# A graph network kernel: one spreading product per row in the softmax chain, and fewer semaphore waits

## The diff under test

Four edits. First, in steps 2 and 5 of the softmax chain VectorE copies the two scanned rows, now neighbours in one tile, into a dense row `lane_rows` of 128 elements each (heads by tiles, the 33rd column left out), and TensorE spreads each with one product of 128 lanes; before, each head had its own product of 32 lanes per row (8 products in step 2, 12 in step 5). The ratio is written spread over 32 elements per head. Second, waits that other waits imply are taken out of TensorE's and ScalarE's streams. Third, in pass one VectorE waits for a batch's turned scores and probabilities only at a batch's first group. Fourth, in pass two VectorE awaits a group's sums once, before the first tile's addition and for all four tiles, in place of once before tiles 0 and 2.

```diff
--- before.py
+++ after.py
@@ -188,11 +188,12 @@
         dst_lanes = sb("dst_lanes", [P, P + 2], I32)
         tile_max = sb("tile_max", [P, 2, H * HS])
         tile_sum = sb("tile_sum", [P, 2, H * HS])
-        sum_fw = sb("sum_fw", [P, H * HS])
-        sum_bw = sb("sum_bw", [P, H * HS + 2])
-        row_fw = sb("row_fw", [P, H * HS])
-        row_bw = sb("row_bw", [P, H * HS + 2])
+        sum_rows = sb("sum_rows", [P, 2 * H * HS + 8])
+        sum_fw, sum_bw = sum_rows[:, 0:H * HS], sum_rows[:, H * HS + 2:2 * H * HS + 4]
+        max_rows = sb("max_rows", [P, 2 * H * HS + 8])
+        row_fw, row_bw = max_rows[:, 0:H * HS], max_rows[:, H * HS + 2:2 * H * HS + 4]
         ends = sb("ends", [P, 2, 2, H * HS], I32)
+        lane_rows = sb("lane_rows", [P, 3, P])
         row_same = sb("row_same", [P, 2, H * HS])
         row_masks = sb("row_masks", [P, 2, H * HS])
         grown = sb("grown", [P, 2, H])
@@ -275,6 +276,7 @@
         ld_x = slot_sems("ld_x", 4)
         rel_ready, r_ready, r_out, emb_sq, emb_ready, pad_ready = (
             sem("rel_ready"), sem("r_ready"), sem("r_out"), sem("emb_sq"), sem("emb_ready"), sem("pad_ready"))
+        lane_rows_ready = sem("lane_rows_ready")
         rel_out, res_ready, row_sum = sem("rel_out"), sem("res_ready"), sem("row_sum")
         yprep, bprep, b2_in, const_ready, rows_ready = sem("yprep"), sem("bprep"), sem("b2_in"), sem("const_ready"), sem("rows_ready")
         kv_mm, kv_sb, kv_out, q_mm, q_sb, q_out = (
@@ -325,6 +327,9 @@
 
         def gathers_to(q):
             return 16 * sum(len(real_tiles(i)) for i in range(q % RING, q + 1, RING))
+
+        def to_lanes(rows_of):
+            return rows_of[0:1, :].rearrange("p (k w) -> p k w", k=2)[:, :, 0:H * HS].rearrange("p k (h t) -> p k h t", h=H)[:, :, :, 0:BT]
 
         def tile_cols(t):
             return slice(t * P, (t + 1) * P)
@@ -517,7 +522,6 @@
 
             def queries(q):
                 pe.wait_ge(hotT_ready, q + 1)
-                pe.wait_ge(q_in[q % 4], 16 * (QT + 1) * (q // 4 + 1))
                 if q >= 2:
                     pe.wait_ge(prod_ready, q - 1)
                 for k in range(QT):
@@ -560,16 +564,11 @@
                     pe.transpose(ps[0:1, bank, P:2 * P], fw[:, P - 1:P], ident)
                     pe.transpose(ps[0:1, bank, 2 * P:3 * P], bw[:, 0:1], ident).then_inc(ends_mm, 1)
                 if step in (2, 5):
-                    pe.wait_ge(row_ready, 4 * b + (2 if step == 2 else 4))
+                    pe.wait_ge(lane_rows_ready, 2 * b + (1 if step == 2 else 2))
                     if step == 5:
                         pe.wait_ge(ratio_ready, 3 * b + 3)
-                    from_fw, from_bw = (row_fw, row_bw) if step == 2 else (sum_fw, sum_bw)
-                    for h in range(H):
-                        lanes = ps[BT * h:BT * (h + 1), bank, :]
-                        pe.matmul(lanes[:, 3 * P:3 * P + 1], from_fw[0:1, HS * h:HS * h + BT], one, start=True, stop=True)
-                        mm = pe.matmul(lanes[:, 3 * P + 1:3 * P + 2], from_bw[0:1, HS * h + 2:HS * h + 2 + BT], one, start=True, stop=True)
-                        if step == 5:
-                            mm = pe.matmul(lanes[:, 3 * P + 2:3 * P + 3], ratio[0:1, 1, h:h + 1].to_broadcast([1, C]), one, start=True, stop=True)
+                    for k in range(2 if step == 2 else 3):
+                        mm = pe.matmul(ps[:, bank, 3 * P + k:3 * P + k + 1], lane_rows[0:1, k, :], one, start=True, stop=True)
                     mm.then_inc(back_mm, 1)
                 if step == 6:
                     pe.wait_ge(shift_ready, 2 * b + 2)
@@ -673,18 +672,15 @@
 
             def hidden1(n):
                 pe.wait_ge(e_in[n % 2], 32 * (n // 2 + 1))
-                if n:
-                    pe.wait_ge(h1_sb, n)
                 pe.matmul(ps[:, 0, :], weights[0:2 * NB, W_M0:W_M0 + P], embb[0:2 * NB, n % 2, :], start=True, stop=True).then_inc(h1_mm, 1)
 
             def hidden2(n):
                 pe.wait_ge(h1_sb, n + 1)
-                if n:
-                    pe.wait_ge(h2_sb, n)
                 pe.matmul(ps[:, 1, :], wt(W_M1), h1s[:, n % 2, :], start=True, stop=True).then_inc(h2_mm, 1)
 
             def edge_weights(q):
-                pe.wait_ge(h2_sb, q // 2 + 1)
+                if q % 2 == 0:
+                    pe.wait_ge(h2_sb, q // 2 + 1)
                 if q >= 2:
                     pe.wait_ge(w_used, q - 1)
                 half, u = q % 2, (q // 2) % 2
@@ -894,14 +890,10 @@
 
             def silu1(n):
                 act.wait_ge(h1_mm, n + 1)
-                if n >= 2:
-                    act.wait_ge(h2_mm, n - 1)
                 nc.scalar.activation(h1s[:, n % 2, :], ps[:, 0, :], ACT.Silu, bias=vec(V_MB0)).then_inc(h1_sb, 1)
 
             def silu2(n):
                 act.wait_ge(h2_mm, n + 1)
-                if n >= 2:
-                    act.wait_ge(w_mm, 2 * n - 2)
                 nc.scalar.activation(h2s[:, n % 2, :], ps[:, 1, :], ACT.Silu, bias=vec(V_MB1)).then_inc(h2_sb, 1)
 
             silu1(0)
@@ -1033,7 +1025,7 @@
                 b = batch_of(q)
                 lane = QT * (q - STARTS[b])
                 dve.wait_ge(prod_ready, q + 1)
-                if b >= 2:
+                if b >= 2 and q == STARTS[b]:
                     dve.wait_ge(scr_mm, b - 1)
                 to = alpha[:, b % 2, :].rearrange("p (h t) -> p t h", h=H)[:, lane:lane + QT, :]
                 v.tensor_reduce(to, work[:, q % 2, :].rearrange("p (t h c) -> p t h c", t=QT, h=H), AX.X, ALU.add).then_inc(score_ready, 1)
@@ -1041,7 +1033,8 @@
             def weigh(j):
                 b = batch_of(j)
                 lane = QT * (j - STARTS[b])
-                dve.wait_ge(probs_mm, b + 1)
+                if j == STARTS[b]:
+                    dve.wait_ge(probs_mm, b + 1)
                 if j >= 3:
                     dve.wait_ge(sum_ready, j - 2)
                 p_of = ps[:, chain_bank(b), 0:P].rearrange("p (h t) -> p t h", h=H)[:, lane:lane + QT, :]
@@ -1094,6 +1087,7 @@
                     v.tensor_tensor_scan(row_bw[0:1, 0:H * HS][:, ::-1], row_masks[0:1, 1, ::-1], tile_max[0:1, 1, ::-1], -BIG,
                                          ALU.min, ALU.max).then_inc(row_ready, 1)
                     dve.wait_ge(row_ready, 4 * b + 2)
+                    v.tensor_copy(lane_rows[0:1, 0:2, :].rearrange("p k (h t) -> p k h t", h=H), to_lanes(max_rows)).then_inc(lane_rows_ready, 1)
                     v.tensor_tensor(grown[0:1, 0, :], row_bw[0:1, 0:H * HS].rearrange("p (h t) -> p h t", h=H)[:, :, 1],
                                     tile_max[0:1, 0, :].rearrange("p (h t) -> p h t", h=H)[:, :, 0], ALU.subtract).then_inc(grown_ready, 1)
                     dve.wait_ge(grown_ready, 2 * b + 1)
@@ -1123,12 +1117,14 @@
                     v.tensor_tensor_scan(sum_bw[0:1, 0:H * HS][:, ::-1], row_same[0:1, 1, ::-1], tile_sum[0:1, 1, ::-1], 0.0,
                                          ALU.mult, ALU.add).then_inc(row_ready, 1)
                     dve.wait_ge(row_ready, 4 * b + 4)
+                    v.tensor_copy(lane_rows[0:1, 0:2, :].rearrange("p k (h t) -> p k h t", h=H), to_lanes(sum_rows)).then_inc(lane_rows_ready, 1)
                     v.tensor_tensor(ratio[0:1, 0, :], sum_bw[0:1, 0:H * HS].rearrange("p (h t) -> p h t", h=H)[:, :, 1],
                                     first_sums, ALU.add).then_inc(ratio_ready, 1)
                     dve.wait_ge(ratio_ready, 3 * b + 1)
                     v.reciprocal(ratio[0:1, 0, :], ratio[0:1, 0, :]).then_inc(ratio_ready, 1)
                     dve.wait_ge(ratio_ready, 3 * b + 2)
-                    v.tensor_tensor(ratio[0:1, 1, :], ratio[0:1, 0, :], first_sums, ALU.mult).then_inc(ratio_ready, 1)
+                    v.tensor_tensor(lane_rows[0:1, 2, :].rearrange("p (h c) -> p h c", h=H), ratio[0:1, 0, :].unsqueeze(2).to_broadcast([1, H, C]),
+                                    first_sums.unsqueeze(2).to_broadcast([1, H, C]), ALU.mult).then_inc(ratio_ready, 1)
                 if step == 5:
                     dve.wait_ge(back_sb, 2 * b + 2)
                     v.tensor_tensor_scan(fw[:], same[:, 0:P], scr[:, 0:P], sum_states[:, b % 2, 0:1], ALU.mult, ALU.add).then_inc(total_ready, 1)
@@ -1326,8 +1322,8 @@
             dve.wait_ge(acc2_step, 1)
             def add2(q, k, base):
                 t = QT * q + k
-                if k % 2 == 0:
-                    dve.wait_ge(sum2_ready, t + 2)
+                if k == 0:
+                    dve.wait_ge(sum2_ready, t + QT)
                 dve.wait_ge(acc2_step, t + 1)
                 to = acc[:, :, bass.ds(base[k], P)]
                 v.tensor_tensor(to, to, ps[:, 4 + 2 * (q % 2) + k // 2, (k % 2) * 256:(k % 2) * 256 + 256]
```

## What the kernel has to compute

```python
# layer 0 (H = 4 heads of C = 32), then layer norms and a 512-wide MLP
alpha = jnp.sum(q[dst] * k[src], axis=-1) / np.sqrt(C)
m = jax.ops.segment_max(alpha, dst, num_segments=N)
e = jnp.exp(alpha - m[dst])
z = jax.ops.segment_sum(e, dst, num_segments=N)
msg = (e / z[dst])[:, :, None] * v[src]
out = jax.ops.segment_sum(msg, dst, num_segments=N).reshape(N, H * C) + x @ Wskip.T + bskip
# layer 1 (s, v: node features times W_up; Y1: unit edge vectors; w: from an MLP on the edge length)
m0 = w[:, 0] * ss
m1 = w[:, 1][:, :, None] * ss[:, :, None] * Y1[:, None, :]
m2 = w[:, 2][:, :, None] * vv
m3 = w[:, 3] * (jnp.einsum('emc,ec->em', vv, Y1) / SQ3)
msg_s = jax.ops.segment_sum(jnp.concatenate([m0, m3], axis=1), receivers, num_segments=num_nodes)
msg_v = jax.ops.segment_sum(jnp.concatenate([m1, m2], axis=1), receivers, num_segments=num_nodes)
```

## The kernel as it stood

| what | value |
|---|---|
| time, median of 3 runs | 2238.64 us (2238.59 to 2240.24) |
| the profiled execution's own time | 2238.72 us |
| its span | 2236.9 us |
| TensorE matmul busy | 1691.6 us (76%) |
| VectorE busy | 1665.8 us (74%) |
| GpSimd busy | 1545.8 us (69%) |
| ScalarE busy | 1263.0 us (56%) |
| chain that ended last | GpSimd 34%, "issue" 11%, VectorE 1% |

### One profiled run, no edit

One profiled execution on the slowest core, in us unless ns is written; L12 is line 12 of the kernel. 1 busy time (PEld: TensorE's weight loads), 2 busy tenths in 40 slices (PEclk: granted clock), 3 DMA queues, 4 the chain that ended last, 5 costly groups with the idle time before them and its releaser, 6 DMA issues. The chain is left out here.

```text
span 2236.9 us, 37370 instructions
## 1 busy us (share of the span) xinstructions
PE 1691.6 (76%) x9706; PEld 1290.7 (58%) x9706; DVE 1665.8 (74%) x4970; ACT 1263.0 (56%) x3058; POOL 1545.8 (69%) x1617
## 2 busy tenths in 40 slices
PE   4465767676666776666588888888988888898886
PEld 3454656565565566555465565655665565566565
DVE  3867877776776777768686777777777777777777
ACT  1476766676566776666465454544444554444454
POOL 3777777777777777775015777777777777777773
PEclk8578766677677666777698999999999999999999
DMA  8787776676667666674001222222222222222221
GB/s 266 219 241 208 202 202 185 196 197 194 189 183 203 191 194 195 179 205 128 1 21 49 55 57 57 56 58 56 55 56 57 57 56 57 56 56 57 56 57 53
DMA packets 242945, 271.84 MB, mean 122 GB/s; under 512 B 46237, under 2 KB 201971, under 8 KB 242221
## 3 DMA queue, kind: packets, MB, share of 16 engines
q0 software_dynamic: 64480, 158.57, 26.0%
q1 hardware_dynamic: 178252, 110.87, 17.2%
HBM read 257.11 MB, written 12.15 MB: 120 GB/s over the span
## 5 line engine op out<-in xcount | busy, mean ns | idle before, releaser
L476 POOL DMA_INDIRECT rows<-kv_tab,src_col x806 | 773.2, 959 | 272.1 <-issue 268.4
L490 POOL DMA_INDIRECT rows<-up_tab,src_col x806 | 766.8, 951 | 266.2 <-issue 245.3
L706 PE MATMUL ps<-hotT,rows 128*128 128x128 f32 x3232 | 430.0, 288 | 125.0 <-DVE rows L1369 124.8
L706 PEld LDWEIGHTS ps<-hotT,rows 128*128 128x128 f32 x3232 | 392.7, 198 | 200.8 <-DVE rows L1369 200.1
L524 PE MATMUL ps<-qwin,hotT 128*128 128x128 f32 x1616 | 326.7, 368 | 140.7 <-ACT hotT L759 78.7
L524 PEld LDWEIGHTS ps<-qwin,hotT 128*128 128x128 f32 x1616 | 295.3, 273 | 162.2 <-issue 80.6
L533 PE MATMUL ps<-hots,msg 128*128 128x128 f32 x1616 | 319.8, 361 | 72.5 <-DVE msg L1048 57.7
L533 PEld LDWEIGHTS ps<-hots,msg 128*128 128x128 f32 x1616 | 279.5, 261 | 108.3 <-DVE msg L1048 91.7
L1333 DVE TENSOR_TENSOR acc<-acc,ps 128x256 f32 x808 | 335.1, 415 | 3.3 <-PE ps L706 1.9
L1348 DVE TENSOR_TENSOR rows<-rows,yvec 128x384 f32<-128x384 f32 x202 | 115.3, 571 | 242.8 <-DMA rows<-up_tab,src_col 242.7
L1029 DVE TENSOR_TENSOR work<-ps,rows 128x512 f32<-128x512 f32 x202 | 138.6, 686 | 179.8 <-issue 109.3
(11 more groups left out here) (169 smaller groups left out, 2085.2 us busy)
## 6 DMA issues: line engine op xcount, KB each, us to landing
qwin<-q_tab SPq DMA_DIRECT2D x808, 64.0 KB
rel<-rel_far SPq DMA_DIRECT2D x202, 128.0 KB
rows<-kv_tab,src_col POOLq DMA_INDIRECT x806
rows<-up_tab,src_col POOLq DMA_INDIRECT x806
rows<-emb_rows SPq DMA_DIRECT2D x202, 16.0 KB
weights<-r_far SPq DMA_DIRECT2D x25, 128.0 KB, 3.9
emb_rows<-weights SPq DMA_DIRECT2D x25, 128.0 KB
kv_tab<-rows SPq DMA_DIRECT2D x12, 256.0 KB, 2.8
```

Source lines behind the costliest of these rows:

```text
L476: nc.gpsimd.indirect_dma_start(kvr[:, q % RING, k, :], None, kv_tab, bass.IndirectOffsetOnAxis(src_col[:, t:t + 1].bitcast(U32), 0)).then_ ...
L490: nc.gpsimd.indirect_dma_start(upr[:, q % RING, k, :], None, up_tab, bass.IndirectOffsetOnAxis(src_col[:, t:t + 1].bitcast(U32), 0)).then_ ...
L706: mm = pe.matmul(ps[:, 4 + 2 * (q % 2) + k // 2, (2 * (k % 2) + m) * P:(2 * (k % 2) + m + 1) * P], left[:, q % 2, k, :], hot2[:, q % 2, k, ...
```

## Forecast, written ahead of the run

The prediction took GpSimd's gathers to bound both passes: 2238.64 us plus 0.4 (pass one's tail) plus 1.6 (pass two's tail), less 0.2 for shorter products, gave 2240.4 us, range 2238.0 to 2243.5 us.

## Timing with the edit

Run time stayed within half a per cent, up by 0.49%.

| kernel | median of the runs | range |
|---|---|---|
| before | 2238.83 us | 2237.01 to 2245.17 |
| after | 2251.19 us | 2246.33 to 2254.55 |

The ratio is 1.0049, with a 95% interval of 1.0038 to 1.0060: the change costs some 11 us (0.0049 x 2238.83). The profiled execution of after took 2251.34 us.

The account below looks back on a forecast made before the run.

Parts of the forecast that it names:

- the size of pass two's end: Behind pass two's last gathers: VectorE's additions for the last two groups start later, about 0.8 us each, 1.6 us in all.
- two delays of 0.8 us: Pass two's tail: waiting for the whole group delays VectorE's additions by about 0.8 us in each of the last two groups.
- The term for the new spreading products: Pass one's tail, steps 2 and 5: plus 0.4 us for VectorE's operations, 0.2 us taken off for shorter products.
- the shorter products: Spreading products on TensorE, said not to be what ends last in step 5; 0.2 us taken off the sum.
- VectorE's copies: Steps 2 and 5: the new copy and a wider last product add some 0.2 us per step, together 0.4 us.
- what is saved or lost vanishes into slack while gathers run: Both passes: TensorE's savings, removed waits and later additions don't count while gathers set the pace; only the tails count.
- The rival that was named, gathers disturbed by VectorE: VectorE's operations slow GpSimd's gathers by 8 ns each, 6.4 us over 806, near 2247 us; slower by over 0.2%: chance 0.08.

## Looking back

### Why the prediction was wrong

The forecast was 2240.4 us, within 2238.0 to 2243.5 us; measured were 2251.19 us beside 2238.83 us before, slower by 0.49%, or 11 us. A cost beyond 0.2% had been given a chance of 0.08.

**The main cause is VectorE's single wait per group in pass two, above all in the last two groups.** Alone, it made the kernel 0.31% (some 7 us) slower; with it put back to pairs of tiles and all else of the change kept, the kernel took 2240.84 us, 10.3 us less than the whole change. Restricted to the last two of 202 groups it cost 0.19% (4.3 us, interval 1.4 to 7.0); in all groups but those, 0.04% (interval -0.08 to 0.16%), no measurable difference, though up to 3.6 us of it may lie there.

**The step that failed is the size of pass two's end.** The prediction put its growth at 1.6 us, two delays of 0.8 us, since VectorE would start adding each of the last two groups' sums that much later; it took 2.05 us for the products of a group, the time at full clock, and gave a lower clock no term. The direction and the place were right: the stretch from the last gather to the end grew from 33.3 to 39.7 us in the profiled executions. Of the 6.4 us, 3.9 lie before the closing layer's first product (2224.74 - 2209.8 against 2214.64 - 2203.6), and of these 2.2 are the slower products of the last two groups (3.43 + 2.88 us against 2 x 2.05), which leaves 1.7 for the delay itself, just what was forecast. The other 2.5 us come in the closing layer, where a product took 0.63 us in place of 0.39 until the clock was back. So 4.7 of the 6.4 us are TensorE's clock: it stood at 1.00 before until the closing layer was done, and after the change it was at half for 3.4 us and then, from 2220.6 us, for 10.2 us.

**Why the clock stayed low.** Falls of 3.4 us are not the change's doing: before had eleven of them in pass two, and one stood near the last gather in five of the eight profiled executions, in three of them without the single wait in the last two groups. In these three the clock was back at full for the closing layer and the end took 34.4 us. Only the three executions with that wait had a long fall, of 10.2, 10.2 and 17.1 us, which reached into the closing layer, and their ends took 39.7 to 40.2 us. The wait makes TensorE and VectorE take turns: VectorE idles until the last piece of a group's products, then TensorE idles until VectorE has caught up (2.80 us before the last group's products and 2.27 before the closing layer, against 1.91 and 1.45 before the change). In the whole change TensorE was busy for 1.01 of the 3.40 us ahead of the long fall. That the wait brings the long fall is shown by these executions, three against five; that its idle time does it fits the rows but was not tried by itself, and why the short falls come at some times and not at others is open. The Trainium skill, "TensorE: Matmul & The Clock Gate", Part 1, says that the gate halves the clock after TensorE has been idle and that it comes back after sustained work. The long fall agrees at both ends (1.01 of 3.40 us busy before it, 5.80 of 5.80 before the clock returned); but in the kernel before TensorE was busy for only 2.28 of 5 us after the last gather (2209 to 2214 us), and the clock stayed at 1.00.

**The term for the new spreading products had the wrong sign.** The prediction took 0.2 us off its sum for the shorter products, after it had said that they aren't what ends last, and added 0.4 us for VectorE's copies: 0.2 us in all for this part. Step 5 of a chain became 0.89 us longer from the scan to ScalarE's copy, 0.57 of it in the products (1.41 us for six pieces of 128 lanes, 0.84 for 24 of 32, at half clock; 0.80 and 0.59 at full) and the rest, 0.32, in VectorE's copy and wider product, which the prediction had put at some 0.2. Three products instead of twelve aren't shorter, since the narrow ones overlap. The Trainium skill, "TensorE: Matmul & The Clock Gate", Part 3, "The mechanism", says that products on different 32 x 32 tiles of the array overlap; the starts 0.03 us apart, of pieces of 0.19 us, agree. Alone, this part cost 0.13% (0.02 to 0.24%), some 3 us. With the 7 us of the single wait that is nearly the whole 11. Where those 3 us lie isn't shown: from pass one's last gather to pass two's first, where the prediction looked, its profile has 147.4 us beside 147.6.

**That what is saved or lost vanishes into slack while gathers run held, nearly.** Taking out the implied waits alone changed nothing (ratio 0.9998). But early in pass one the gathers' ring of buffers had no room: GpSimd's waits, after the change, by releaser (us in total, times, longest):

```profile
POOL rows L481 <- issue: 265.7, 785, 26.7
...
POOL rows L481 <- DVE msg L1041: 10.0, 21, 2.1
```

Two gathers were held for 2.1 us each, the first at 147.20 us, for VectorE's weighted values of the eighth group (`msg`), which came 1.7 us later than before. The two add 3.6 us to the usual 0.3 us between gathers, more than the 2.9 us that pass one's gathers took longer; other gathers gave the rest back. The kernel with the pair waits back shows one such wait of 2.1 us. Both have the longer chain and the implied waits out; of the kernels with one of these alone, and of the kernel before, no profile shows it (longest 0.3 us), so what brings it is open.

**The rival that was named, gathers disturbed by VectorE, exists, but the change isn't shown to feed it.** The prediction priced it at 8 ns more per gather, 6.4 us; in pass two the mean went from 951 to 955 ns. Gathers that VectorE holds up (the last section has the rows) set how long pass two's gathers take: each takes 0.944 us otherwise, and if one takes off what exceeds that, the stretch is 1004.5 or 1004.6 us in six of the eight profiled executions and 1005.2 in two. Of the 806 gathers 19 took over 1.1 us before and 21 after, 10 with the 128-lane products alone, and 51 and 54 in the two kernels that split the single wait, which took 1023.5 and 1024.1 us here. The 54 stand in the kernel that awaits pairs of tiles in all groups but two, so the single wait isn't what makes them. The 2.7 us by which pass two's gathers were longer after the change are such gathers in one execution, and the kernel with the single wait in all groups but the last two has no measurable cost.

### To carry to other kernels

Price the end of a stage, behind the last transfer, by itself and at both clock levels: there the waits are on the path (1.7 of 6.4 us here), and behind a coarser wait TensorE may run at half clock through the work that follows (4.7 of 6.4 us). Merge waits where transfers set the pace, if at all; keep the finer ones in the last groups. Fewer products are not less time when the narrow ones overlapped: read the span of the whole burst, not its count.

### Of the hardware, not expected

Gathers that start shortly into a VectorE product of two operands in SBUF take longer. Before, pass two, start us and duration us:

```profile
2107.07 0.94 POOL L490 DMA_INDIRECT rows<-up_tab,src_col  x1 [0.30 <-issue]
2108.27 0.56 DVE L1348 TENSOR_TENSOR rows<-rows,yvec 128x384 f32<-128x384 f32 x1 [1.09 <-DMA rows<-up_tab,src_col]
2108.32 1.33 POOL L490 DMA_INDIRECT rows<-up_tab,src_col  x1 [0.30 <-issue]
...
2109.95 0.94 POOL L490 DMA_INDIRECT rows<-up_tab,src_col  x1 [0.30 <-issue]
```

Issued 0.05 us into a product of 0.56 us (L1348), the gather takes 1.33 us; its neighbours take 0.94. In before's pass two, all 19 gathers over 1.1 us begin 0.05 to 0.25 us into such a product (L1348 or L1369), none that begins there takes less, and the later the start, the shorter (1.33 us at 0.05, 1.14 at 0.24). Gathers that begin in a product's first 0.04 us aren't held (0.94 to 0.95 us). Of 204 that begin 0.04 to 0.25 us into VectorE's addition to the accumulator (L1333), one of whose operands lies in PSUM, all take 0.94 to 0.95 us but one, and that one is 0.15 us into L1369 as well. The Trainium skill, "SBUF — State Buffer", "Who interferes with whom", says that a VectorE instruction with two SBUF inputs contends with a GpSimd instruction that reads SBUF. The gathers' row numbers lie in SBUF (`src_col`), and the rows agree; that it is the reading of these that waits, no run here shows.
